# A four-layer kernel with its work around the second routing reordered, and unread matmuls on TensorE ahead of three stages

## The chip, the cores and the metric

One Trainium2 chip, one of its cores. The metric is the device time of one launch in microseconds (us); lower is better. The kernel is written in Bass: every engine has its own instruction list in program order, and the engines wait for each other on semaphores.

## What is computed

Four layers, each adding a feed-forward block to x (1024 tokens of 256 channels). Each block reads `c`, the sigmoid of x times a ratio that is made by two scans over time from inputs that don't depend on x.

```python
# cond: nf, df (forward) and nb, db (backward) are decaying sums of exp(k)*v and exp(k)
ratio = (nf + nb - ekv + euk * vf) / max(df + db - ek + euk, 1e-8)
c = sigmoid(x) * ratio * (0.8 + 0.2 * tf)
# four layers, each on its own c
x = x + ffn0(c)   # router of 8 experts, two of them per token
x = x + ffn1(c)   # router: argmax of 8, at most 128 tokens per expert, and a shared expert
x = x + ffn2(c)   # weights and activations rounded to fp8, one scale per row
x = x + ffn3(c)   # weights and activations rounded to fp8, one scale per 32 elements
# ffn1, for each of 8 experts and the shared one
h = silu(xd @ W1) * (xd @ W3);  out = gate * (h @ W2) + shared
```

## The kernel before

Tokens are worked on in tiles of 128, 8 tiles in all. The kernel runs through five stages.

1. **Layer 0's ratios and routing (0 to 70 us).** Eight scan groups (KT = 2 halves of the channels times 4 batches) are made on VectorE (DVE), summed and transposed on TensorE (PE). `route0` finds for every token its two experts and for each of T0 = 23 tiles its expert. `rank(0)` and a product of 16 small matmuls (L725) invert the table of slots.
2. **Layer 0's experts (70 to 223 us).** T0 steps of `step0`: transpose of the gathered rows `xg` (`x_turn`), gate and up products into `psA` and `psB` (`gate_up`, 512 columns, fp32), transpose of h (`h_turn`), and `down` into `psY`. Beside them DVE, ScalarE (ACT) and GpSimd (POOL) make one scan group of a later layer per step: `scan_forward` (L1332), ACT's `scale_forward`, `scan_backward` (L1340), POOL's `add_own_terms` (three additions or products, L428, L430, L433), `divide` (a reciprocal, L1346, and one product into `rbuf`, L1349), PE's `turn_group`, ACT's `keep_group`. The last of these groups, 29 to 31, end after the experts do.
3. **The second routing (223 to 252 us).** x is read back tile by tile (SyncE, L374). ACT takes its sigmoid (`sigmoid_x1`, L1143), DVE multiplies it by the ratio (`make_c`, L1411), PE transposes the product (`turn_c`) and, once ACT has copied it (`keep_cT`, L973), multiplies it by the router's weights (`score`, L619, 8 columns). `route1` on DVE is a chain of small instructions that ends in the tables of slots (L1542, L1544). In the same stage the five units of layer 2's gate and up weights are finished: DVE rounds a unit (`round_unit2`, L1740 and L1741), ACT scales it into the single buffer `wq` (`result_unit2`), PE transposes it into `psW` (`turn_unit2`, part of `psH`), and ACT copies it (`keep_unit2`).
4. **Layer 1's experts (249 to 344 us).** T1 = 16 steps of `step1`: four with the shared expert, eight experts, four shared again, gate and up with 352 columns. POOL writes c to `slots1` in the order of the experts by eight indirect DMAs (`scatter1`, L498); SyncE reads an expert's tile back into `xg` once all eight have landed (L379). Along with the steps run the 12 units of layer 3's weights (`quant3` on DVE, `abs_unit` on ACT, `unit3_result` on POOL, `turn_unit3` on PE, `keep_gu3` or `keep_down3` on ACT); POOL loads each unit into one of two buffers `raw3` (`load_unit3`, L489). `shares1` on DVE takes the exponentials of the router's scores from ACT (L1180), for a gate that is first used when experts' rows are added to x (`combine1`, L1810, from 338 us).
5. **Layers 2 and 3 (344 to 513 us).** 16 steps over x with `gate`, `up` and `down`; the first needs x rounded by DVE (L1594) and layer 2's weights split by POOL.

What orders the work around the change is written out by hand: each engine's list fixes what comes next on it, and a wait holds back all that stands behind it. `wq` and `psW` are single, so `result_unit2(u)` waits for `turn_unit2(u - 1)`, and `turn_unit2(u)` for `keep_unit2(u - 1)`. `load_unit3(i)` for i = 0 and 1 writes where the rounding arguments of units 0 to 2 of layer 2 lie, and `own`, which POOL's `add_own_terms` uses. ACT holds one set of function tables at a time: Sigmoid, Silu and Exp take an ACT_TABLE_LOAD each when the function changes.

## Time and profile before

| | |
|---|---|
| time before, median of 3 runs | 516.25 us (514.22 to 517.87) |
| the profiled execution's own time | 514.71 us |
| its span | 513.0 us |
| PE busy (matmul) | 433.3 us, 84% |
| DVE busy | 436.7 us, 85% |
| ACT, POOL busy | 256.3 us (50%), 214.5 us (42%) |
| mean granted clock of TensorE | 0.933 |
| chain that ended last | PE 54%, DVE 27%, issue 7%, ACT 5%, DMA 4%, POOL 2% |

The profile is of one execution. Times in its views are microseconds from the start of the span; the profiled execution's time is 1.7 us more than its span. [...] An fp32 matmul stands in PE's records as two, so a gate product of two matmuls is "x4", and the ends of matmuls are modelled. A bracket behind a row says how long its engine had been idle, and who ended that.

### The profile page before, as it was taken

Reading aid. Unit: us, or ns where it says so; the run is one execution under the profiler, and the core shown is the slowest. Engines: PE = TensorE matmul, PEld = TensorE weight load, DVE = VectorE, ACT = ScalarE, POOL = GpSimd, SP = SyncE. Lnnn points to the kernel's source line nnn. Section 1 sums busy time; section 2 is a strip of 40 time slices with the busy share of each in tenths; the row PEclk is TensorE's granted clock in tenths of the full one; section 3 lists DMA queues with packets and bytes.
Section 4 is the critical chain, followed back from the end, with each engine's and each line's share of the span. In section 5 each row is a group of like instructions: output and inputs, shape, how many; then the busy total and the mean of one; then the engine's idle time right before and its main releaser. Section 6 shows DMA issues by size and latency. Waiting matters only on the chain.

```text
span 513.0 us, 7427 instructions
## 1 busy us (share of the span) xinstructions
PE 433.3 (84%) x1934; PEld 284.4 (55%) x1935; DVE 436.7 (85%) x764; ACT 256.3 (50%) x495; POOL 214.5 (42%) x229
## 2 busy tenths in 40 slices
PE   0698149999999999937796899967989998999986
PEld 0587125556555565626564677644655555666654
DVE  5898977999999999977778897678898979998875
ACT  3745514444444576436672555545377856523321
POOL 3002516888998888852365456285000100000000
PEclk9889559999999999985699799998899999999999
DMA  7997301222222222259952232220000000000000
GB/s 242 450 425 293 108 22 29 41 42 42 41 41 41 40 43 41 31 129 316 403 203 72 73 112 83 84 56 0 2 0 0 1 0 1 10 10 20 11 10 20
DMA packets 21319, 46.02 MB, mean 90 GB/s; under 512 B 3041, under 2 KB 15330, under 8 KB 20770
## 3 DMA queue, kind: packets, MB, share of 16 engines
q1 hardware_dynamic: 13474, 32.02, 16.7%
q0 software_dynamic: 6672, 12.72, 11.8%
q10 hardware_dynamic: 1152, 1.05, 0.6%
q8 instruction: 8, 0.13, 0.1%
q14 instruction: 13, 0.11, 0.1%
HBM read 37.39 MB, written 9.44 MB: 91 GB/s over the span
## 4 chain that ended last, share of the span: by engine, by line
PE 54%; DVE 27%; issue 7%; ACT 5%; DMA 4%; POOL 2%; DVEq 0%; SPq 0%; ACTq 0%; POOLq 0%
PE psA L645 16%; PE psB L645 14%; PE psY L645 9%; PE psH L593 5%; DVE later L1332 4%; DVE both_b L1617 2%; DVE qs L1571 2%; PE psB L619 2%; DVE big L1590 2%; PE psX L593 1%; DMA v_cb<-side_in 1%; DVE acc L1346 1%; DVE spare L1567 1%; DMA spare<-w3q_in 1%; DVE big L1567 1%
## 5 line engine op out<-in xcount | busy, mean ns | idle before, releaser
L645 PE MATMUL psA<-big,xgT 128*128 (+3 forms) x220 | 87.3, 509 | 1.7 <-ACT xgT L980 1.6
L645 PE MATMUL psB<-big,xgT 128*128 (+3 forms) x220 | 81.8, 482 | 0.0
L645 PE MATMUL psY<-big,hT_b 128*128 (+3 forms) x280 | 67.2, 381 | 1.5 <-ACT hT_b L993 0.8
L645 PEld LDWEIGHTS psB<-big,xgT 128*128 128x128 f32 (+1 forms) x220 | 36.9, 168 | 36.3 <-issue 26.1
L980 ACT ACTIVATE xgT<-psX 128x256 f32<-128x256 f32 (+1 forms) x55 | 20.9, 380 | 69.7 <-PE psX L593 69.6
L645 PEld LDWEIGHTS psY<-big,hT_b 128*128 128x128 f32 (+1 forms) x280 | 50.3, 190 | 8.1 <-issue 1.5
L645 PEld LDWEIGHTS psA<-big,xgT 128*128 128x128 f32 (+1 forms) x220 | 34.8, 173 | 25.1 <-issue 16.4
L576 POOL TENSOR_TENSOR v_cb<-ek,ratio (+1 forms) x16 | 11.1, 711 | 79.3 <-ACT ek L1286 78.5
L1346 DVE RECIPROCAL acc<-acc 128x256 f32<-128x256 f32 x24 | 41.8, 1740 | 2.7 <-POOL acc L428 2.7
L461 POOL DMA_INDIRECT x_sum<-y_b,spare x23 | 36.8, 1599 | 12.7 <-ACT y_b L1068 7.5
L1340 DVE TENSOR_TENSOR_SCAN acc<-decay,later,spare 128x256 f32<-128x256 f32 x48 | 33.4, 738 | 1.6 <-ACT spare L964 0.8
L593 PEld LDWEIGHTS psX<-ident,xg 128*128 128x128 f32 x110 | 14.7, 145 | 35.2 <-issue 24.6
L593 PE MATMUL psX<-ident,xg 128*128 128x128 f32 x110 | 22.1, 283 | 13.5 <-DVE xg L1594 6.7
L986 ACT ACTIVATE both_b<-psA 128x512 f32<-128x512 f32 (+1 forms) x39 | 21.1, 542 | 22.7 <-PE psA L645 22.2
L443 POOL DMA_INDIRECT xg<-c_rows,token_of x23 | 23.5, 1023 | 20.2 <-PE psB L749 7.0
L1617 DVE TENSOR_TENSOR both_b<-both_b,psB 128x512 f32<-128x512 f32 (+1 forms) x39 | 23.3, 599 | 9.1 <-PE psB L645 8.9
L964 ACT ACTIVATE spare<-later,rest 128x512 f32<-128x512 f32 x24 | 17.4, 723 | 24.3 <-DVE later L1332 24.2
L420 POOL DMA_INDIRECT r<-gu_in,idx x10 | 10.2, 1017 | 45.7 <-DMA x_sum<-r 43.0
L645 PE MATMUL psB<-r,xgT 128*128 128x512 f32 x64 | 29.0, 595 | 0.0
L645 PE MATMUL psA<-r,xgT 128*128 128x512 f32 x64 | 29.0, 595 | 0.0
L428 POOL TENSOR_TENSOR acc<-acc,ratio 128x256 f32<-128x256 f32 x24 | 26.2, 1090 | 5.9 <-DVE acc L1340 5.3
L593 PE MATMUL psH<-ident,both_b 128*128 128x128 f32 x140 | 23.4, 286 | 5.8 <-DVE both_b L1617 4.3
(285 smaller groups left out, 1027.1 us busy)
## 6 DMA issues: line engine op xcount, KB each, us to landing
big<-w_in SPq DMA_DIRECT2D x3, 4096.0 KB, 26.8
big<-w_in SPq DMA_DIRECT2D x6, 704.0 KB, 12.4
spare<-w3q_in POOLq DMA_DIRECT2D x12, 256.0 KB, 3.0
big<-w_in SPq DMA_DIRECT2D x3, 768.0 KB, 14.2
big<-w_in SPq DMA_DIRECT2D x6, 352.0 KB, 4.2
big<-w_in SPq DMA_DIRECT2D x3, 384.0 KB, 5.3
x_tok<-x_in SPq DMA_DIRECT2D x1, 1024.0 KB, 9.3
slots<-r SPq DMA_DIRECT2D x1, 1024.0 KB
```

Of the source, the lines that this page charges most:

```text
L428: pool.tensor_tensor(acc[:, 1, :], acc[:, 1, :], row(ratio, j), ALU.add).then_inc(own_den_added, 1)
L443: pool.indirect_dma_start(out=xg[:, :], out_offset=None, in_=c_rows0, in_offset=bass.IndirectOffsetOnAxis(ap=token_of[:, t:t + 1].bitcast( ...
L461: pool.indirect_dma_start(out=x_sum, out_offset=bass.IndirectOffsetOnAxis(ap=sum_row[:, t:t + 1].bitcast(U32), axis=0), in_=y_b[:, :], in_ ...
L593: return pe.transpose(dst, src, ident[0:rows, 0:rows])
L645: mm = pe.matmul(ps, a, b, start=(i == 0), stop=(i == len(terms) - 1))
L964: act.activation(forward_part[:, :, :], forward[:, :, 0:TIME], ACT.Copy, scale=col(rest, j))\
L980: act.activation(dst[:, :, :], psX[:, :, :], ACT.Copy).then_inc(S.xT_sb, 1)
L986: act.activation(dst[:, 0:F], psA[:, 0:F], ACT.Silu, scale=scale).then_inc(S.silu_sb, 1)
L1332: dve.tensor_tensor_scan(forward[:, i, :], d, x, 0.0, ALU.mult, ALU.add).then_inc(fwd_scanned, 1)
L1340: dve.tensor_tensor_scan(acc[:, i, TIME - 1::-1], d, forward_part[:, i, TIME - 1::-1], forward[:, i, TIME:TIME + 1], ALU.mult, ALU.add).th ...
L1346: link(dve.reciprocal(acc[:, 1, :], acc[:, 1, :]))
L1617: return tt(dst[:, 0:F], src[:, 0:F], psB[:, 0:F], ALU.mult)
```

## The change

Three kinds of edit.

**Unread matmuls.** A helper `keep_busy` issues matmuls into a part of `psH` whose result nobody reads: four of 512 columns before the first `x_turn` of layer 0's experts (behind the wait for layer 0's weights, ahead of the wait for the routing), eight of 256 columns between `turn_unit2(1)` and `turn_unit2(2)`, and two of 352 columns before the first `x_turn` of layer 2.

**The stage of the second routing.** On DVE `round_unit2` of units 0 and 1 stands between `scan_forward(31)` and `divide(30)`, unit 2 before `divide(31)`, unit 3 where unit 1 was, and only unit 4 after the last `make_c`. On PE `turn_unit2` of units 1 and 2 stands before the first `turn_c`, and `turn_group(31)` after the last `score`. ACT follows: the results of units 1 and 2 come before the sigmoids, four sigmoids run ahead of the first `keep_cT` and not three, and units 3 and 4 are what is left behind it. POOL loads the first two units of layer 3 once the scans have ended and units 0 to 2 are rounded, then scatters five tiles, not four, before its first `unit3_result`, and three before its second, none after it.

**The exponentials and the shares of layer 1.** The Exp on ACT stands after `step1(3)`, no longer before `step1(1)`, and `shares1` on DVE after `quant3(3)`, no longer after `quant3(0)`. (In layer 0, DVE's wait for the first sigmoids also stands a few instructions later.)

Line numbers in rows of the changed kernel are its own (L1332 is L1347 there, L1740 is L1752, L986 is L995).

TensorE, from the last `down` of layer 0's experts to the first transposes of c (`rbuf` is a scan group, `wq` a unit of layer 2's weights, `v_cb` the tile of c); "-" is before, "+" is now:

```order
 L645 MATMUL psY<-big,hT_b 128x256
-L593 MATMUL psA<-ident,rbuf 128x128 x4
-L593 MATMUL psH<-ident,wq 128x128 x4
-L593 MATMUL psA<-ident,rbuf 128x128 x2
+L593 MATMUL psA<-ident,rbuf 128x128 x2
+L593 MATMUL psH<-ident,wq 128x128 x4
+L593 MATMUL psA<-ident,rbuf 128x128 x2
+L593 MATMUL psH<-ident,wq 128x128 x4
+L745 MATMUL psH<-ratio,ident 128x256 x8
+L593 MATMUL psH<-ident,wq 128x128 x4
 L593 MATMUL psA<-ident,v_cb 128x128 x2
```

Three units and not one are transposed ahead of c, with the eight unread matmuls among them, and one scan group fewer.

VectorE at the same place, before (`later` and `acc` are the scans, `r` with `spare` is a unit's rounding, `v_cb` is c):

```order
L1332 SCALAR_TENSOR_TENSOR later<-decay,r 128x257
L1346 RECIPROCAL acc<-acc 128x256
L1349 SCALAR_TENSOR_TENSOR rbuf<-acc 128x256
L1340 SCALAR_TENSOR_TENSOR acc<-decay,later,spare 128x256 x2
L1740 SCALAR_TENSOR_TENSOR r<-spare,r 128x512
L1741 SCALAR_TENSOR_TENSOR r<-spare,r 128x512
L1346 RECIPROCAL acc<-acc 128x256
```

And now:

```order
L1347 SCALAR_TENSOR_TENSOR later<-decay,r 128x257
L1752 SCALAR_TENSOR_TENSOR r<-spare,r 128x512
L1753 SCALAR_TENSOR_TENSOR r<-spare,r 128x512
L1752 SCALAR_TENSOR_TENSOR r<-spare,r 128x512
L1753 SCALAR_TENSOR_TENSOR r<-spare,r 128x512
L1361 RECIPROCAL acc<-acc 128x256
L1364 SCALAR_TENSOR_TENSOR rbuf<-acc 128x256
L1355 SCALAR_TENSOR_TENSOR acc<-decay,later,spare 128x256 x2
L1752 SCALAR_TENSOR_TENSOR r<-spare,r 128x512
L1753 SCALAR_TENSOR_TENSOR r<-spare,r 128x512
L1361 RECIPROCAL acc<-acc 128x256
```

Two more units are rounded ahead of the last two divisions.

ScalarE ahead of the second step of layer 1's experts, before (`big` is the last unit kept, `r` the router's scores, `both_b` the Silu, `hT_b` the first h):

```order
L1077 ACTIVATE big<-psH 128x2x256
L1180 ACT_TABLE_LOAD
L1180 ACTIVATE r<-r 128x64
L1148 ACTIVATE xg<-v_cb 128x256
L993 ACTIVATE hT_b<-psH 128x256
L995 ACTIVATE hT_b<-psH 96x128
L986 ACT_TABLE_LOAD
L986 ACTIVATE both_b<-psA 128x352
```

And now the same place, then the place two steps later to which the Exp has gone:

```order
L1086 ACTIVATE big<-psH 128x2x256
L1164 ACTIVATE xg<-v_cb 128x256
L1002 ACTIVATE hT_b<-psH 128x256
L1004 ACTIVATE hT_b<-psH 96x128
L995 ACTIVATE both_b<-psA 128x352
```

```order
L1194 ACTIVATE r<-psH 128x4x128
L1251 ACT_TABLE_LOAD
L1251 ACTIVATE r<-r 128x64
L1002 ACTIVATE hT_b<-psH 128x256
L1004 ACTIVATE hT_b<-psH 96x128
L1082 ACTIVATE spare<-spare 128x512
L995 ACT_TABLE_LOAD
L995 ACTIVATE both_b<-psA 128x352
```

Both table loads go with the Exp; their number stays the same.

The diff, cut to its core:

```diff
@@ -489,6 +489,7 @@
                 pool.dma_start(raw3[:, i, :], w3q_in[bass.ds(u, 1), :, :].rearrange("a p c -> (a p) c"))\
                     .then_inc(ld_raw3[i], 16)
 
+            pool.wait_ge(own_added, LAYERS * GROUPS)
             for i in range(2):
                 pool.wait_ge(w2_rounded, i + 2)
                 load_unit3(i, i)
@@ -515,15 +516,14 @@
                 return pool.tensor_tensor(half(w, 0), remainder, half(remainder, 1), ALU.subtract)
 
             pool.wait_ge(routed, 2)
-            for t in range(TILES // 2):
+            for t in range(TILES // 2 + 1):
                 scatter1(t)
             unit3_result(0, 0)
             load_unit3(2, 0)
-            for t in range(TILES // 2, TILES - 1):
+            for t in range(TILES // 2 + 1, TILES):
                 scatter1(t)
             unit3_result(1, 1)
             load_unit3(3, 1)
-            scatter1(TILES - 1)
             unit3_result(2, 0)
             load_unit3(4, 0)
 
@@ -739,7 +739,13 @@
                 e = pe.value_load(eid[0:1, bass.ds(t, 1)], min_val=0, max_val=E - 1)
                 return lambda j, n: [w2_0[0:n, j, bass.ds(e, 1), :].rearrange("p a f -> p (a f)")]
 
+            def keep_busy(ps, moving, n):
+
+                for _ in range(n):
+                    pe.matmul(ps, ident[:, :], moving, start=True, stop=True)
+
             pe.wait_ge(ld_w0, 48)
+            keep_busy(psH[:, 0:F0], w1_0[:, 0, 0, :], 4)
             pe.wait_ge(routed, 1)
             x_turn(S0, 0, slots_in(S0), first=True)
             gate_up(S0, 0, F0, *w0(0), first=True)
@@ -777,10 +783,13 @@
             step0(T0 - 1, lambda: turn_group(T0 + GROUPS - 3), last=True)
             h_turn(S0, T0 - 1, h_b, F0)
             down(S0, T0 - 1, hT_b, F0, wd0(T0 - 1))
-            for j in range(T0 + GROUPS - 2, LAYERS * GROUPS - 1):
-                turn_group(j)
+            assert LAYERS * GROUPS == T0 + GROUPS + 1
+            turn_group(T0 + GROUPS - 2)
             turn_unit2(0, first=True)
-            turn_group(LAYERS * GROUPS - 1)
+            turn_group(T0 + GROUPS - 1)
+            turn_unit2(1)
+            keep_busy(psH[:, 0:TIME], ratio[:, 0, :], 8)
+            turn_unit2(2)
 
 
             def turn_unit3(u):
@@ -824,14 +833,13 @@
                 if t == 5:
                     x_turn(S1, 0, shared, first=True)
             score(1, TILES - 1)
-            turn_unit2(1)
+            turn_group(LAYERS * GROUPS - 1)
             rank(1)
             pe.wait_ge(ld_shared1, 16 * 3)
             gate_up(S1, 0, F1, *w1e(0), first=True)
-            turn_unit2(2)
+            turn_unit2(3)
             x_turn(S1, 1, shared)
-            for u in (3, 4):
-                turn_unit2(u)
+            turn_unit2(4)
 
             def step1(t, e_in, e_down, ready, unit=None, rest=None, first=False, last=False):
 
@@ -906,6 +914,7 @@
                 gate(t + 1, then)
                 down(S23, t - 1, before[5], before[0], before[3], first=first)
 
+            keep_busy(psH[:, 0:F1], w1_1[:, 0, 0, :], 2)
             x_turn(S23, 0, tile_ready, first=True)
             pe.wait_ge(wq_kept, U2 + U3 + 3)
             pe.wait_ge(w2_split, U2 + 1)
@@ -1122,8 +1131,10 @@
             keep_hT(S0, T0 - 1, hT_b, F0)
             keep_y(S0, T0 - 1, T0 - 1, col(share_of, T0 - 1))
             scale_forward(LAYERS * GROUPS - 1)
-            for j in range(T0 + GROUPS - 2, LAYERS * GROUPS - 1):
+            def keep_late_group(j):
                 keep_group(j, j, j - (LAYERS - 1) * GROUPS)
+
+            keep_late_group(T0 + GROUPS - 2)
 
             def result_unit2(u):
 
@@ -1137,6 +1148,11 @@
 
             act.preload_act_table_set("sigmoid_and_others")
             result_unit2(0)
+            keep_unit2(0)
+            result_unit2(1)
+            keep_late_group(T0 + GROUPS - 1)
+            keep_unit2(1)
+            result_unit2(2)
 
             def sigmoid_x(t, semaphore, n):
                 act.wait_ge(semaphore, n)
@@ -1151,33 +1167,26 @@
             def sigmoid_x1(t):
                 sigmoid_x(t, x_summed[t], 16)
 
-            for t in range(2):
+            for t in range(4):
                 sigmoid_x1(t)
-            keep_unit2(0)
-            keep_group(LAYERS * GROUPS - 1, LAYERS * GROUPS - 1, GROUPS - 1)
-            sigmoid_x1(2)
+            keep_unit2(2)
             for t in range(TILES):
                 keep_cT(1, t)
-                if t + 3 < TILES:
-                    sigmoid_x1(t + 3)
+                if t + 4 < TILES:
+                    sigmoid_x1(t + 4)
                 if t == 2:
                     copy_x1(0)
                 elif t == 5:
                     keep_xT(S1, 0, first=True)
-            result_unit2(1)
+            keep_late_group(LAYERS * GROUPS - 1)
+            result_unit2(3)
             copy_x1(1)
-            keep_unit2(1)
-            result_unit2(2)
             silu(S1, 0, silu_b, F1, first=True)
-            keep_unit2(2)
-            result_unit2(3)
+            keep_unit2(3)
+            result_unit2(4)
             keep_xT(S1, 1)
             abs_unit(U2, wt[0], wt_m)
-            keep_unit2(3)
-            result_unit2(4)
             keep_unit2(4)
-            act.wait_ge(exps_in, 2)
-            act.activation(rt1[:, 10, :, :], rt1[:, 8, :, :], ACT.Exp, scale=-1.0).then_inc(exps_out, 1)
 
             def keep_gu3(i):
 
@@ -1236,6 +1245,12 @@
             step1(1, lambda: keep_gu3(0), copy=3, first=True, rounds=rounds(0))
             for t in range(2, AHEAD):
                 step1(t, lambda: keep_gu3(t - 1), rounds=rounds(t - 1))
+
+            def exps1():
+                act.wait_ge(exps_in, 2)
+                act.activation(rt1[:, 10, :, :], rt1[:, 8, :, :], ACT.Exp, scale=-1.0).then_inc(exps_out, 1)
+
+            exps1()
             step1(AHEAD, lambda: keep_gu3(AHEAD - 1), rounds_first=rounds(AHEAD - 1), rounds=rounds(AHEAD))
             keep_gu3(AHEAD)
             step1(AHEAD + 1, lambda: keep_gu3(AHEAD + 1), keep=lambda: keep_y1(AHEAD, None), rounds=rounds(AHEAD + 1))
@@ -1653,13 +1668,14 @@
             link(dve.tensor_copy(idx2f[:, :], idx2[:, :]))
             link(tt(idx2f[:, :], idx2f[:, :], row_no[:, :], ALU.add))
             dve.tensor_copy(idx2[:, :], idx2f[:, :]).then_inc(idx2_set, 1)
-            dve.wait_ge(sig_done, 1)
             for b in range(1, BATCH):
                 scan_group0(KT * b)
                 divide_group0(KT * b - 1)
                 scan_group0(KT * b + 1)
                 divide_group0(KT * b)
                 dve.wait_ge(grp_kept, KT * b)
+                if b == 1:
+                    dve.wait_ge(sig_done, 1)
                 for i in range(TILES // BATCH):
                     make_c(0, c0, sig0, TILES // BATCH * (b - 1) + i)
             divide_group0(GROUPS - 1)
@@ -1729,10 +1745,6 @@
                     group_and_h0(layer * GROUPS + g, g)
                 steps.leave(g1 - g0)
             assert T0 == (LAYERS - 1) * GROUPS - 1
-            scan_forward(LAYERS * GROUPS - 1, ek_z[:, GROUPS - 1, :], ekv_z[:, GROUPS - 1, :])
-            divide(LAYERS * GROUPS - 2)
-            scan_backward(LAYERS * GROUPS - 1)
-
             def round_unit2(u):
 
                 dve.wait_ge(wq_abs, u + 1)
@@ -1740,15 +1752,20 @@
                 link(stt(b, m, LEAST_ROUND, b, ALU.max, ALU.add))
                 stt(b, m, LEAST_ROUND, b, ALU.max, ALU.subtract, reverse1=True).then_inc(w2_rounded, 1)
 
-            round_unit2(0)
+            scan_forward(LAYERS * GROUPS - 1, ek_z[:, GROUPS - 1, :], ekv_z[:, GROUPS - 1, :])
+            for u in range(2):
+                round_unit2(u)
+            divide(LAYERS * GROUPS - 2)
+            scan_backward(LAYERS * GROUPS - 1)
+
+            round_unit2(2)
             divide(LAYERS * GROUPS - 1)
             for t in range(TILES):
                 dve.wait_ge(sig_done, 1 + t + 1)
                 make_c(1, c_tok, sig, t)
                 if t == 3:
-                    round_unit2(1)
-            for u in range(2, U2):
-                round_unit2(u)
+                    round_unit2(3)
+            round_unit2(4)
 
             def quant3(u, i, pair, read, meanwhile):
 
@@ -1782,8 +1799,7 @@
 
             for t in range(AHEAD):
                 quant3(t, t % 2, t // 2, U2 + t - 1 if t > 1 else None, lambda: h1_and_y(t))
-                if t == 0:
-                    shares1()
+            shares1()
             quant3(AHEAD, AHEAD % 2, AHEAD // 2, U2 + AHEAD - 1, lambda: None)
             for t in range(AHEAD, AHEAD + 2):
                 quant3(t + 1, (t + 1) % 2, (t + 1) // 2, U2 + t, lambda: h1_and_y(t))
```

## Rows read from the trace of the kernel before

**Rows 1.** The chain that ended last: start us, us, what

```profile
72.21 3.78 PE psA L645 x4
...
80.36 1.72 PE psA L645 x4
...
258.03 1.28 ACT L1180
...
260.34 1.28 ACT L986
```

**Rows 2.** Windows: us, busy of PE, PEld, DVE, ACT, POOL, PEclk, DMA share, GB/s

```profile
53.00:54.00 1.00, 0.25 (x3) 0.15 (x2) 1.00 (x2) 1.00 (x2) 0.69 (x2) 0.80 0.63 203
77.00:78.00 1.00, 1.00 (x3) 0.27 (x2) 0.00 (x0) 0.95 (x2) 0.00 (x0) 0.76 0.00 0
227.00:228.00 1.00, 0.00 (x0) 0.00 (x0) 0.79 (x1) 0.00 (x0) 0.92 (x3) 0.84 1.03 118
236.00:248.00 12.00, 11.06 (x54) 10.26 (x52) 8.92 (x21) 7.51 (x22) 1.21 (x2) 0.50 1.03 373
251.00:252.00 1.00, 1.00 (x4) 0.61 (x3) 0.92 (x4) 0.47 (x1) 0.13 (x1) 0.72 1.05 411
```

**Rows 3.** The timeline of PE: start us, us, instruction, idle time before it

```profile
33.68 1.06 PE L619 MATMUL psB<-gw,hT_b 128*128 128x8 f32 x8 [0.40 <-ACT hT_b L973]
...
47.27 0.59 PE L700 MATMUL psY<-ratio,ident 128*128 128x256 f32 x2
...
70.99 0.66 PE L593 MATMUL psX<-ident,xg 128*128 128x128 f32 x2 [4.66 <-DMA xg<-c_rows,token_of]
...
229.48 0.69 PE L593 MATMUL psA<-ident,rbuf 128*128 128x128 f32 x2 [6.23 <-DVE rbuf L1349]
234.04 1.11 PE L593 MATMUL psH<-ident,wq 128*128 128x128 f32 x4 [3.87 <-ACT wq L1135]
...
235.71 0.63 PE L593 MATMUL psA<-ident,v_cb 128*128 128x128 f32 x2
...
244.69 1.72 PE L619 MATMUL psB<-gw,hT_b 128*128 128x8 f32 x8
...
248.59 2.69 PE L645 MATMUL psA<-big,xgT 128*128 128x352 f32 x4
...
283.97 1.09 PE L593 MATMUL psH<-ident,wq 128*128 128x128 f32 x4 [6.14 <-ACT r L1185]
```

**Rows 4.** The timeline of DVE

```profile
78.62 0.69 DVE L1617 TENSOR_TENSOR both_b<-both_b,psB 128x512 f32<-128x512 f32 x1 [3.41 <-PE psB L645]
...
227.21 1.75 DVE L1346 RECIPROCAL acc<-acc 128x256 f32<-128x256 f32 x1 [2.69 <-POOL acc L428]
...
230.77 1.15 DVE L1740 SCALAR_TENSOR_TENSOR r<-spare,r 128x512 f32<-128x512 bf16 x1
...
242.05 0.68 DVE L1740 SCALAR_TENSOR_TENSOR r<-spare,r 128x512 f32<-128x512 bf16 x1
...
259.62 0.22 DVE L1424 TENSOR_REDUCE rs<-r 128x8 f32<-128x64 f32 x1 [2.84 <-ACT r L1180]
...
264.25 0.68 DVE L1571 TENSOR_REDUCE qs<-spare 128x16 f32<-128x512 f32 x1
...
274.44 0.68 DVE L1571 TENSOR_REDUCE qs<-spare 128x16 f32<-128x512 f32 x1
...
352.85 0.95 DVE L1851 SCALAR_TENSOR_TENSOR big<-psB,x_scale,big 128x704 f32<-128x704 f32 x1 [0.51 <-PE psB L645]
```

**Rows 5.** The timeline of POOL

```profile
251.87 1.01 POOL L498 DMA_INDIRECT slots<-v_cb,slot_w  x1 [7.54 <-DVE slot_r L1544]
...
258.53 0.60 POOL L489 DMA_DIRECT2D spare<-w3q_in  x1
```

**Rows 6.** Line L489, the loads of layer 3's units, from issue to landing

```profile
DMA to landing us min/median/max: 2.8/3.0/6.7
```

**Rows 7.** The timeline of ACT, at the start of layer 2

```profile
351.34 0.85 ACT L986 ACTIVATE big<-psA,x_scale 128x704 f32<-128x704 f32 x1
```

## The prediction

> **What bounds the kernel now.** I read the page first: matmuls on TensorE and work on DVE share the chain that ended last, 54% and 27%. So the question at each of the changed places is which of the two is late there, and the page's busy shares don't answer it. Then I read four views.
>
> The chain [rows 1] passes through both places where something is to be had. At 72.21 the first gate product of layer 0 takes 3.78 us; the same four records take 1.72 us at 80.36. At 258.03 and 260.34 it passes through two table loads of 1.28 us, for the Exp and for the Silu behind it.
>
> The windows [rows 2] give the clock. [...] A window in which it changed dates the change: 0.76 in 77 to 78 means that half speed ended at 77.5, 0.72 in 251 to 252 that it ended at 251.6; 0.80 in 53 to 54 is a fall at 53.6 and 0.84 in 227 to 228 one at 227.7.
>
> PE's timeline [rows 3] says what the engine did before. Full speed came 5.3 us after the product at 72.21 began and 3.0 us after the one at 248.59. The fall at 227.7 came 4.4 us after PE had gone idle (6.23 us before 229.48, so at 223.3); the one at 53.6 came 5.8 us after the last sum of 256 columns (47.27 to 47.86), with transposes and scores between. PE is idle from 66.3 to 70.99 (4.66 us). The eight tiles of the second routing take from 235.71 to 246.4, 1.18 us each with one x_turn and a last score. DVE's timeline [rows 4] shows it waiting for PE at 78.62 (3.41 us), for POOL at 227.21 (2.69 us) and for the Exp at 259.62 (2.84 us).
>
> **Place 1, four matmuls of 512 columns before layer 0's experts.** One costs 3.78 / 2 = 1.9 us at half speed and 1.72 / 2 = 0.86 at full speed [rows 1]. They start at 66.3. If full speed comes after 3.0 us, 1.6 are done and 2.4 follow in 2.1: 5.1 us in all. If it comes after 5.3, 2.8 are done and the rest takes 1.0: 6.3. I take the middle, 5.7, so x_turn starts at 72.0, 1.0 late. From its start to the gate product's are 1.2 us now, some 1.0 at full speed; gate and up then take 2 x 1.72 = 3.4, and end at 76.5. DVE's h, at 78.62 now, starts at 76.6: 2.0 us gained (2.6 and 1.4 at the ends). DVE had been idle since 75.2, so it isn't late then, and the steps behind are a chain of PE and DVE that moves with it. Unfavourable end: the clock stays low until the matmuls and the product are over; then x_turn comes at 66.3 + 7.6 = 73.9 and 2.9 us are lost.
>
> **Place 2, up to the scores.** DVE idles for 2.69 us before the division at 227.21. Into that go four rounding instructions of 0.68 us (242.05) up to 1.15 (230.77, with POOL at its additions) [rows 4]: 2.8 to 4.6 us. I take 3.6, so division 30 starts 0.9 late. Two units' rounding leaves the stretch behind the last make_c; that stretch was hidden by PE's scores and is worth nothing. The late division puts the first c at some 236 instead of 235.1.
>
> PE gets group 30 some 2.2 us after that division starts, at 230.3, then turns it (0.7) and unit 1 (1.1, as at 234.04 [rows 3]), and begins the eight matmuls at 232.1. Each is half of those above, 0.95 or 0.43 us. By the same two delays they take 5.0 to 6.2 us; with 5.6, and 0.45 for unit 2, the first turn_c starts at 238.2, 2.5 us later than now. This is the price, and c's 0.9 us is hidden under it. What it buys: at full speed the scores of two tiles take 1.06 us at 33.68 against 1.72 at 244.69 [rows 3], and transposes take half; I take 0.7 us a tile for 1.18. But nothing wide follows, and by the two falls full speed lasts 4.4 to 5.8 us from the last wide matmul. With 5.1, less the unit's 0.45, 6.6 tiles are done; 1.4 tiles, the x_turn and the last score follow at half speed in some 2.1. The scores end at 238.2 + 4.7 + 2.1 = 245.0 against 246.4: 1.4 gained. Ends: full speed to the end and early, 2.8 gained; never, 8 x 0.95 = 7.6 for the matmuls and 10.7 for the tiles, 4.5 lost. route1 and its 5 us of small instructions are unchanged, so the slots are known at 250.4, not 251.8.
>
> **Place 2, behind the scores.** The Exp and its two loads leave the chain, and with them DVE's 2.84 us at 259.62. Alone that and the 1.4 would be 4.2. What is late next is POOL. Its first load goes out at 258.53, behind four scatters and a product that began at 251.87 [rows 5], so a scatter is about 1.3. With five scatters from 250.4 it goes out at 258.4, no earlier than now. It lands in 2.8 to 6.7 us [rows 6]; I take 4, as layer 1's weights still load beside it. quant3(2), at 264.25 now [rows 4], then starts at 262.4, 1.9 earlier, and DVE, ready near 260, waits. Before quant3(4) come shares1 (0.7, three small instructions, which used to be done by then) and the Exp on ACT behind its keep_gu3(2), with 1.28 + 0.26; the load of the third unit hides part. I put quant3(4) at 272.8 for 274.44: 1.6 us gained, with place 2's 1.4 inside it and not beside it. The hidden half: the Silu's table load falls in a stretch in which ACT waits for DVE. PE's 6.14 us of idleness before 283.97 [rows 3] hang on quant3(4) and stay, 1.6 us earlier. The scatters that end sooner take away PE's short wait for xg, which this counts. Ends: scores 2.8 early give 3 us, scores 4.5 late cost 3.8.
>
> **Place 3, two matmuls before layer 2.** They take 1.2 us in a gap of 2.2, so they delay nothing. Where they keep the clock up, the first product is faster by some 1.5 us. But DVE's h at 352.85 also needs the Silu, which ends at 352.19 [rows 4, 7]: at most 0.6. I take 0.3, between nothing and that. The moved wait for the first sigmoids and the earlier unit loads change nothing that is waited for.
>
> **The sum.** 2.0 + 1.6 + 0.3 = 3.9 us. Against the profiled execution, 514.71 (span 513.0 and 1.7 around it), that is 510.8. That execution lies 1.54 us below the median, 516.25, so the median comes to 512.3. About 1% (5 us) is what a measurement of this kernel can tell from no change.
>
> [...] Rows show the rounding at 1.15 us beside POOL's additions and 0.68 without them [rows 4]. [...]
>
> **Rivals.**
> [...]
> 2. The clock stays up through scores and the first product of layer 1. For it: the 5.8 us at 53.6. Against it: twelve busy microseconds at 0.50 didn't raise it [rows 2]. The scores end 2.8 early, the product is 1.3 faster, place 1 at its good end 2.6: 2.6 + 3.5 + 0.6 = 6.7, so 509.5.
> 3. POOL takes all at place 2: the load lands after 6.7 us, quant3(2) starts at 265.1, as now, and shares1 comes on top; 0.5 lost. With 1.4 from place 1: 515.3.
> 4. Slower: the eight matmuls are pure delay. It decides if the clock rises so late that it falls back before a few tiles are done: scores 4.5 late, 3.8 us at quant3(4), less 2.0 from place 1: 518.1. From 2.5 us of lateness on, place 2 eats place 1.
>
> **Chances.** Forecast 0.45, rivals 0.10, 0.20, 0.15 and 0.10. The range goes from 508.5 (rival 2, less 1 us, as three runs of before spread over 3.65) to 517.0, which leaves out most of rival 4. Faster by over 1% is under 511.1: rival 2 and a third of the forecast's cases, 0.37. Slower by over 1% is beyond 521.4: both bad ends together, 0.08. The rest, 0.55, is within 1%.
>
> **What would show it.** PEclk reaches 1.0 before the first gate product, which takes 1.72 us; DVE's L1617 there starts near 76.6. The eight matmuls take 5 to 6.2 us, turn_c starts near 238 and the last score ends near 245 (counted in times of before, less 2.0). PEclk falls in the tiles' stretch; if it holds, rival 2. DVE waits for a load of L489 at quant3(2) and no longer for Exp. PE's idle 6 us before a unit's transposes remain. The forecast is wrong if the first stage starts no earlier, if scores end later than 246.4 less place 1's gain, or if the idle 6 us shrink.

## The result and the profile after

The changed kernel takes 508.8 us (median of 4, 507.55 to 509.64) where the kernel before took 517.06 in the same series: ratio 0.9848, 95% interval [0.9817, 0.9878]. Measured again on another chip it was 509.59 against 515.64, ratio 0.9875 [0.9834, 0.9916]. By the ratios 6.4 to 7.9 us are gained (6.1 and 8.3 by the medians), where the sum forecast 3.9. The profiled execution took 508.51 us, its span is 506.8 us (513.0 before), its mean clock 0.952 (0.933).

The windows, for [rows 2] (us; busy of PE, PEld, DVE, ACT, POOL; PEclk, DMA share, GB/s). PEclk is the mean granted clock of TensorE in the window, as a share of full speed. Read in windows of 0.1 us it is 0.50 or 1.00 in all fourteen profiles, and something between only in the window of a change (for the 0.76 of [rows 2]: 0.50 in 77.0 to 77.4, 1.00 in 77.6 to 78.0):

```profile
69.00:70.00 1.00, 1.00 (x4) 0.33 (x3) 1.00 (x2) 0.00 (x0) 0.00 (x0) 0.87 0.00 0
70.00:71.00 1.00, 0.44 (x4) 0.22 (x2) 0.93 (x5) 0.38 (x1) 0.50 (x1) 1.00 0.00 0
233.00:243.00 10.00, 8.40 (x63) 7.13 (x62) 7.01 (x19) 6.36 (x19) 0.17 (x1) 1.00 0.98 355
243.00:244.00 1.00, 0.51 (x10) 0.51 (x11) 0.53 (x3) 0.98 (x3) 0.00 (x0) 0.67 1.05 405
343.00:360.00 17.00, 13.71 (x90) 8.13 (x91) 15.28 (x37) 9.04 (x17) 6.17 (x8) 1.00 0.01 1
```

Full speed is there before the first gate product of layer 0 (it begins at 70.78). It holds through all eight tiles of the scores and falls at 243.3; twelve microseconds of that stretch stood at 0.50 before. (The clock held so long in this profile and in three others; in the rest it fell sooner, as told below.) The last row has 1.00 through the first 17 us of layer 2.

PE, for [rows 3]:

```profile
63.13 0.49 PE L725 MATMUL psB<-spare 128*128 128x46 bf16 x8 [0.65 <-DVE spare L1491]
63.44 6.56 PE L745 MATMUL psH<-big,ident 128*128 128x512 f32 x8
69.84 0.38 PE L593 MATMUL psX<-ident,xg 128*128 128x128 f32 x2
70.78 1.98 PE L645 MATMUL psA<-big,xgT 128*128 x4 [0.56 <-ACT xgT L989]
...
228.89 5.70 PE L745 MATMUL psH<-ratio,ident 128*128 128x256 f32 x16
...
240.48 1.18 PE L619 MATMUL psB<-gw,hT_b 128*128 128x8 f32 x8
...
279.30 1.09 PE L593 MATMUL psH<-ident,wq 128*128 128x128 f32 x4 [7.63 <-ACT r L1194]
...
341.97 0.58 PE L593 MATMUL psX<-ident,xg 128*128 128x128 f32 x2
```

The four matmuls are x8 and the eight x16, so one in fp32 is two records; the bf16 matmuls of L725 are one each (two rows of x8 for the 16). The four take 6.4 us, up to the x_turn at 69.84, and the gate product behind them 1.98 instead of 3.78 [rows 1]. The eight take 5.5, up to the turn at 234.43. But the first row is the surprise: the last L725 pair, ahead of every place that I costed, ran at 65.85 before.

DVE, for [rows 4]:

```profile
21.59 0.69 DVE L1382 TENSOR_TENSOR_SCAN acc<-decay,ek 128x256 f32<-128x256 f32 x1
...
74.77 0.69 DVE L1632 TENSOR_TENSOR both_b<-both_b,psB 128x512 f32<-128x512 f32 x1 [2.27 <-ACT both_b L995]
...
222.07 2.18 DVE L1752 SCALAR_TENSOR_TENSOR r<-spare,r 128x512 f32<-128x512 bf16 x1
224.29 1.09 DVE L1753 SCALAR_TENSOR_TENSOR r<-spare,r 128x512 f32<-128x512 bf16 x1
225.30 1.74 DVE L1361 RECIPROCAL acc<-acc 128x256 f32<-128x256 f32 x1
...
241.69 0.22 DVE L1542 COPY r<-psB 128x64 f32<-128x64 f32 x1 [1.43 <-PE psB L619]
...
259.23 0.69 DVE L1586 TENSOR_REDUCE qs<-spare 128x16 f32<-128x512 f32 x1 [2.09 <-DMA spare<-w3q_in]
...
269.21 0.22 DVE L1439 TENSOR_REDUCE rs<-r 128x8 f32<-128x64 f32 x1 [0.89 <-ACT r L1251]
269.47 0.20 DVE L1565 RECIPROCAL rs<-rs 128x8 f32<-128x8 f32 x1
269.70 1.51 DVE L1566 TENSOR_TENSOR rs<-rs 128x8 f32<-128x8 f32 x1
271.25 0.69 DVE L1586 TENSOR_REDUCE qs<-spare 128x16 f32<-128x512 f32 x1
```

The scan at 21.59 follows on the instruction ahead of it without a wait. Before, the same scan stood at 22.93 and had waited for the sigmoids of ACT:

```profile
22.93 0.69 DVE L1367 TENSOR_TENSOR_SCAN acc<-decay,ek 128x256 f32<-128x256 f32 x1 [1.28 <-ACT ratio L1040]
```

Of the last four rows above the first three are `shares1` at its new place, and the fourth is quant3(4). It comes at 271.25, only 3.2 us earlier than before, though route1 came 4.75 us earlier (241.69 for 246.44).

### The profile page after: what moved, and what is told of

The parts are those of the page before. It is cut to its first block, busy times and chain, and to the rows that moved or that the text cites. A ratio compares the mean times of both kernels' runs of the same rounds, so it can differ in the third digit from the quotient of the medians.

```text
span 506.8 us, 7484 instructions
## 1 busy us (share of the span) xinstructions
PE 437.7 (86%) x1962; PEld 285.9 (56%) x1963; DVE 437.6 (86%) x764; ACT 255.3 (50%) x495; POOL 214.2 (42%) x229
## 3 DMA queue, kind: packets, MB, share of 16 engines
q10 hardware_dynamic: 1152, 1.05, 0.6%
## 4 chain that ended last, share of the span: by engine, by line
PE 52%; DVE 31%; issue 7%; DMA 3%; ACT 3%; POOL 2%; DVEq 1%; SPq 0%; ACTq 0%; POOLq 0%
PE psA L645 14%; PE psB L645 13%; PE psY L645 9%; PE psH L593 5%; DVE later L1347 4%; DVE qs L1586 2%; PE psH L745 2%; DVE big L1605 2%; DVE both_b L1632 2%; DMA spare<-w3q_in 2%; PE psB L619 1%; PE psX L593 1%; DVE big L1582 1%; DVE big L1609 1%; DVE spare L1582 1%
## 5 line engine op out<-in xcount | busy, mean ns | idle before, releaser
L645 PE MATMUL psA<-big,xgT 128*128 (+3 forms) x220 | 83.2, 489 | 1.7 <-ACT xgT L989 1.6
L645 PEld LDWEIGHTS psA<-big,xgT 128*128 128x128 f32 (+1 forms) x220 | 33.6, 168 | 23.5 <-issue 13.8
L576 POOL TENSOR_TENSOR v_cb<-ek,ratio (+1 forms) x16 | 10.9, 698 | 78.2 <-ACT ek L1301 76.8
L461 POOL DMA_INDIRECT x_sum<-y_b,spare x23 | 36.8, 1600 | 12.8 <-ACT y_b L1077 7.6
L995 ACT ACTIVATE both_b<-psA 128x512 f32<-128x512 f32 (+1 forms) x39 | 21.1, 542 | 23.6 <-PE psA L645 23.1
L428 POOL TENSOR_TENSOR acc<-acc,ratio 128x256 f32<-128x256 f32 x24 | 26.2, 1091 | 6.7 <-DVE acc L1355 6.1
```

The lines of the kernel that those rows point to most:

```text
L428: pool.tensor_tensor(acc[:, 1, :], acc[:, 1, :], row(ratio, j), ALU.add).then_inc(own_den_added, 1)
L461: pool.indirect_dma_start(out=x_sum, out_offset=bass.IndirectOffsetOnAxis(ap=sum_row[:, t:t + 1].bitcast(U32), axis=0), in_=y_b[:, :], in_ ...
L645: mm = pe.matmul(ps, a, b, start=(i == 0), stop=(i == len(terms) - 1))
L995: act.activation(dst[:, 0:F], psA[:, 0:F], ACT.Silu, scale=scale).then_inc(S.silu_sb, 1)
```

## The experiments

Each run is a kernel with one edit. I read each by stages, from one profile: **A** start of the span to the last L725 pair; **B** from there to DVE's first h of layer 0 (74.77 above); **C** from DVE's last h of layer 0 to route1's COPY (241.69); **D** from there to quant3(4) (271.25); **E** to quant3(8); **F** to the end of the span. The stretch between B and C, layer 0's experts, was 140.0 to 140.9 us in all fourteen profiles.

| kernel | A | B | C | D | E | F | span | median | ratio to before |
|---|---|---|---|---|---|---|---|---|---|
| before | 65.8 | 12.8 | 27.6 | 28.0 | 21.9 | 216.7 | 513.0 | 516.25 | |
| changed | 63.1 | 11.6 | 26.5 | 29.6 | 20.3 | 215.2 | 506.8 | 508.80 | 0.9848 |
| changed, again | 62.7 | 11.4 | 26.1 | 30.0 | 20.1 | 215.2 | 506.0 | 509.59 | 0.9875 |
| sigmoid wait back | 66.1 | 11.0 | 27.0 | 30.6 | 20.7 | 216.3 | 512.6 | 511.64 | 0.9913 |
| before + wait moved | 63.5 | 12.2 | 27.5 | 33.8 | 22.1 | 216.5 | 516.0 | 513.59 | 0.9969 |
| no first four | 63.8 | 12.9 | 27.2 | 30.2 | 20.2 | 215.1 | 509.8 | 511.94 | 0.9919 |
| no eight | 63.3 | 10.8 | 28.7 | 29.7 | 20.4 | 216.4 | 509.9 | 511.58 | 0.9919 |
| no last two | 63.4 | 11.4 | 26.5 | 33.0 | 20.4 | 216.6 | 511.3 | 511.98 | 0.9923 |
| no unread at all | 63.1 | 13.7 | 29.0 | 28.9 | 20.2 | 217.7 | 512.8 | 514.59 | 0.9977 |
| Exp back | 63.2 | 10.4 | 27.4 | 26.7 | 21.2 | 215.0 | 504.7 | 507.07 | 0.9827 |
| scatters back | 64.4 | 11.0 | 27.0 | 30.2 | 19.4 | 215.2 | 507.8 | 509.93 | 0.9885 |
| one unit ahead | 63.7 | 10.8 | 30.6 | 29.0 | 19.7 | 215.1 | 509.7 | 511.52 | 0.9923 |
| last weights late | 63.8 | 11.1 | 26.2 | 28.6 | 20.7 | 216.4 | 507.0 | 508.39 | 0.9848 |
| weights and table | 63.4 | 11.2 | 27.4 | 29.3 | 19.8 | 215.1 | 507.0 | 509.04 | 0.9849 |

Each ratio is to the kernel before as measured in the same series. The intervals are 0.002 to 0.004 to either side, 1 to 2 us. Undoing one of the four parts (the wait, the four, the eight, the two) gives a ratio clear of the changed kernel's first, but not of its second, so the sizes of the parts come from the stages, which are one profile a kernel. A stage of the same edit repeats within 1 us or so, except D.

### The sigmoid wait, put back and moved alone

```
+            dve.wait_ge(sig_done, 1)
             for b in range(1, BATCH):
...
-                if b == 1:
-                    dve.wait_ge(sig_done, 1)
```

> The changed kernel with one thing undone: DVE waits for the first sigmoids ahead of its whole loop over the batches again, as in the kernel before. Theory A (the wait held up the front of the kernel): DVE waits for ACT's sigmoid for about 1.3 us near 22 us, the last pair of L725 ends near 65.8 us instead of 63.1, TensorE's granted clock falls near 23 us, and the time is 2.7 us above that of the changed kernel (508.8, so about 511.5; ratio to before about 0.990). Theory B (the step of the prediction: the wait holds up nothing that is waited for): L725 ends near 63.1 as in the changed kernel, and the time stays at 508.8 (ratio 0.985).

Measured 511.64 us, ratio 0.9913 [0.9881, 0.9946]. DVE waits again:

```profile
23.17 0.69 DVE L1382 TENSOR_TENSOR_SCAN acc<-decay,ek 128x256 f32<-128x256 f32 x1 [1.27 <-ACT ratio L1049]
...
66.07 0.49 PE L725 MATMUL psB<-spare 128*128 128x46 bf16 x8 [0.65 <-DVE spare L1491]
```

The clock falls to 0.50 near 23 us and returns near 30, and L725 runs where it did before. Theory A holds, with one addition. Before, DVE had three more short waits in this stretch that the changed kernel has not or has shorter:

```profile
30.17 0.42 DVE L1383 SCALAR_TENSOR_TENSOR rbuf<-psX,spare 128x256 f32<-128x256 f32 x1 [0.45 <-PE psA L593]
...
37.73 0.42 DVE L1378 SCALAR_TENSOR_TENSOR spare<-psH,spare 128x256 f32<-128x256 f32 x1 [0.47 <-ACT spare L1030]
...
48.17 0.42 DVE L1378 SCALAR_TENSOR_TENSOR spare<-psH,spare 128x256 f32<-128x256 f32 x1 [0.60 <-ACT spare L1030]
```

With the wait put back they are there again (0.44, 0.47 and 0.59). With the 1.28 they are 2.8 us, of which 0.2 is left in the changed kernel. The smaller waits don't all hang on the moved wait, though. In seven of the twelve profiles with the wait moved the last of them is still 0.56 to 0.60 us, and with the scatters back all three are there (0.61, 0.47 and 0.60). In the same seven the clock fell between 21 and 25 us, and A is 63.2 to 64.4, against 62.7 to 63.4 in the other five; so the clock is a small part. On average A is 63.45 with the wait moved and 65.96 without.

The same move, alone, in the kernel before:

> The kernel before with one thing moved alone: DVE's wait for the first sigmoids goes behind the first batch's group work. Theory A: L725's last pair ends near 63.1 us instead of 65.85, everything behind comes as much earlier, and the time falls by 2.7 us (ratio about 0.995, near 514.3 for a median of 517.06). Theory B (the prediction's step): no change, ratio 1.000. In between: the front gains 2.7 us and a later stage that waits for a transfer or for a colder TensorE gives a part back, ratio 0.996 to 0.999.

Ratio 0.9969 [0.994, 0.9998], between the two theories. L725 came at 63.52, 2.3 us earlier, yet the profiled run was 3 us longer than before. Stage D is 5.8 us longer. Of it 1.8 us are lost before quant3(1), a stretch in which full speed came back 7.9 us after route1's COPY (5.2 before) and was gone again from 254.9 to 258.3. The other 3.9 us are lost between quant3(3) and quant3(4), where DVE waits 4.95 us for PE instead of 1.02, and PE itself had waited for the rows of a tile:

```profile
272.50 0.69 PE L593 MATMUL psX<-ident,xg 128*128 128x128 f32 x2 [3.03 <-DMA xg<-slots]
```

Before, this x_turn waited 0.50 us. The last scatter was issued 1 us earlier than before (265.38 for 266.32), but SP's read of the slots behind it went out at 270.17 instead of 268.91. The twelve times spread from 511.5 to 518.4, those of the kernel before in the same series (23) from 513.4 to 517.9. That the long ones are this wait is argued from the one profile and not shown.

### The unread matmuls, all and one group at a time

```
-            keep_busy(psH[:, 0:F0], w1_0[:, 0, 0, :], 4)
...
-            keep_busy(psH[:, 0:TIME], ratio[:, 0, :], 8)
...
-            keep_busy(psH[:, 0:F1], w1_1[:, 0, 0, :], 2)
```

> The changed kernel without its unread matmuls (the four, the eight and the two), all else as it is; nothing of what is computed is left out. The prediction's sizes: 2.0 us back at place 1, 1.4 at the scores and 0.3 at place 3, so 3.7 us over the changed kernel (near 512.5, ratio to before about 0.992). The two profiles read side by side: 1.1 us back at place 1 (DVE's h behind the first gate product near 75.9 instead of 74.8), about 0.9 at the scores, and 0.6 to 2 at place 3, where the clock of the changed kernel also stays up for the second gate product: 2.6 to 4.0 us. Rival 4 of the prediction (they are pure delay at the scores): the scores end earlier without them and the time is at or below that of the changed kernel, 508.8.

514.59 us, ratio 0.9977 [0.9958, 0.9996]: by the ratios 5.3 to 6.6 us over the changed kernel, more than either sum allowed. B is 13.7, C 29.0 and F 217.7.

> The changed kernel without the four unread matmuls ahead of layer 0's experts alone. By the prediction's working this costs 2.0 us (DVE's h behind the first gate product near 76.8 instead of 74.8). By the two profiles side by side it costs 1.1 us, since in the changed kernel h waits for the Silu and its table load of 1.28 us and no longer for the product. If neither holds and the earlier clock was there anyway (a warm TensorE from the earlier front), it costs nothing and the first gate product takes 1.7 to 2.0 us without them too.

Ratio 0.9919 [0.9891, 0.9948]. The gate product is cold again (70.17, 3.77 us) and B is 12.9. Over all runs B is 11.1 with the four (10 runs) and 12.9 without (4 runs): they are worth 1.8 us. My 1.1 from two profiles had compared a kernel with its clock up at 23 us and one without, and B is longer where it was up: 11.4 against 10.9 with the four, 13.7 against 12.6 without. Like for like the four are worth 1.8 to 2.3.

> The changed kernel without the eight unread matmuls ahead of the second routing's scores alone. From the kernel without all three groups, where the scores ended 2.5 us later relative to the last product of layer 0: 2.5 us back at route1 (near 244.2 instead of 241.7), which at quant3(4) is 2 us or less since a load is waited for in between; 1.5 to 2.5 us slower than the changed kernel. By the prediction's own terms, 1.4 us plus the 0.9 of the rounding that they hide: at most 2.3, and PE would begin the first turn_c 2.5 us earlier. Rival (pure delay): faster than the changed kernel.

Ratio 0.9919 [0.9887, 0.9951], C 28.7. With both kernels that round two units ahead and have no eight, C is 28.9; with the eight it is 26.8 on average (9 runs, 26.1 to 27.4); before and with the wait moved alone it is 27.5. So the eight are worth 2.1 us, the rounding ahead of the division costs 1.4, and 0.7 is left. The average of 26.8 hides two cases. In four profiles (both of the changed kernel, no last two, last weights late) the clock held through the tiles, and C is 26.1 to 26.5. In the other five it fell within them, and C is 27.0 to 27.4, 0.3 below before. The row of the last score, 1.18 us at 240.48 above, is 1.71 us long in these five. With the Exp back:

```profile
240.05 1.71 PE L619 MATMUL psB<-gw,hT_b 128*128 128x8 f32 x8
```

The price of the eight is small, as PE's rows in the kernel without unread matmuls show:

```profile
233.94 1.12 PE L593 MATMUL psH<-ident,wq 128*128 128x128 f32 x4 [3.02 <-ACT wq L1143]
235.46 0.69 PE L593 MATMUL psA<-ident,v_cb 128*128 128x128 f32 x2 [0.40 <-DVE v_cb L1423]
```

PE waits 3.02 us there for ACT's unit 2. Counted from the last h of layer 0 (216.99 there, 215.17 in the changed kernel), the first turn_c starts after 18.5 us without the eight and 19.7 with them. They delay the tiles by 1.2 us here and not by 5.5; over all profiles it is 18.2 and 18.5 us without them and 18.5 to 19.7 with them, 0.9 us on average.

> The changed kernel without the two unread matmuls ahead of layer 2 alone. The prediction: 0.3 us slower (0 to 0.6), since DVE's h waits for the Silu as well. What the kernel without all three groups suggests: 1.5 to 2.5 us slower, because the granted clock then also falls during the products of the next tiles (in the kernel before it fell at 346.9 and again at 360.8), which the prediction did not count. If the first holds, h (L1867 in the changed kernel at 347.85) comes 0.3 later and everything behind it too; if the second, the distance from that h to the end of the program is longer by over 1 us.

Ratio 0.9923 [0.9894, 0.9952], but 3 us of its profile are a load that DVE waited for in D (4.16 us at quant3(2)), which has nothing to do with the edit. F is 216.6. F is 216.9 without the two (4 runs) and 215.5 with them (10 runs, seven of them at 215.0 to 215.2): 1.4 us. This kernel's windows show where:

```profile
345.00:349.00 4.00, 3.44 (x13) 1.62 (x13) 3.42 (x10) 2.84 (x7) 3.28 (x6) 0.57 0.00 0
359.00:363.00 4.00, 4.00 (x19) 2.32 (x18) 3.56 (x12) 2.41 (x5) 0.00 (x0) 0.57 0.00 0
```

The clock is down twice, at the first gate product and at the third, 14 us later, as before the change. With the two matmuls it was down from 338.9 to 342.3 in the changed kernel, under the unread matmuls, and then stayed up. So the two took 2.5 us (339.44 to 341.97) and not 1.2.

The three of the ten with F at 216.3 to 216.4 are another case: there the clock didn't fall near 339 at all, but for 3.4 us near the end. With the last weights late:

```profile
336.00:346.00 10.00, 7.21 (x38) 4.14 (x36) 7.92 (x19) 5.04 (x14) 9.04 (x12) 1.00 0.00 0
499.00:502.00 3.00, 3.00 (x10) 2.43 (x10) 0.36 (x1) 0.60 (x1) 0.00 (x0) 0.50 0.00 0
```

The kernel without any unread matmuls had that late fall too, beside its two early ones, which is 1.1 us of its 217.7. Like for like the two matmuls are worth 1.3 to 1.5 us.

### The rounding, the scatters and the Exp

One unit's rounding ahead of division 30 instead of two:

```
-            for u in range(2):
-                round_unit2(u)
+            round_unit2(0)
...
-            round_unit2(2)
+            for u in (1, 2):
+                round_unit2(u)
```

(and ACT keeps group 30 before it scales unit 1).

> The changed kernel with one unit's rounding instead of two ahead of division 30; the second unit is rounded behind that division, with the third (ACT keeps group 30 before it scales the second unit). In the changed kernel the second unit's pair took 2.18 and 1.09 us beside POOL's additions, and they 1.83 us instead of 1.33. [...]

Ratio 0.9923 [0.9896, 0.9949]; C is 30.6, 4 us more. POOL's additions of the changed kernel, and then of this one:

```profile
221.27 1.61 POOL L461 DMA_INDIRECT x_sum<-y_b,spare  x1 [3.06 <-ACT y_b L1077]
222.31 1.34 POOL L428 TENSOR_TENSOR acc<-acc,ratio 128x256 f32<-128x256 f32 x1
222.99 1.83 POOL L430 TENSOR_TENSOR spare<-ratio,v_cb 128x256 f32<-128x256 f32 x1
224.90 0.98 POOL L433 TENSOR_TENSOR acc<-acc,spare 128x256 f32<-128x256 f32 x1
```

```profile
222.01 1.70 POOL L461 DMA_INDIRECT x_sum<-y_b,spare  x1 [3.71 <-ACT y_b L1077]
223.13 1.34 POOL L428 TENSOR_TENSOR acc<-acc,ratio 128x256 f32<-128x256 f32 x1
223.81 1.34 POOL L430 TENSOR_TENSOR spare<-ratio,v_cb 128x256 f32<-128x256 f32 x1
225.23 0.63 POOL L433 TENSOR_TENSOR acc<-acc,spare 128x256 f32<-128x256 f32 x1
```

With no rounding of DVE beside them L430 takes 1.34 us instead of 1.83 and L433 0.63 instead of 0.98, and the pair of DVE beside them took 2.18 + 1.09 us where the pair ahead of it took 0.66 + 0.69. So both engines' instructions were longer beside each other here; the cause the rows don't show. But it isn't POOL that made the division late. The reciprocal waits for L428 alone, which took 1.34 us in both kernels; in the changed kernel it starts behind DVE's own second unit. The division came 4.2 us after the start of the last scan instead of 5.1, so 0.9 earlier; here it waited 2.25 us for L428, and POOL had issued its y scatter 0.7 later. The price is elsewhere. Unit 1 was rounded at 228.06 instead of 222.07, PE waited 3.88 us for it, the eight began at 232.24 instead of 228.89, and the clock fell at 242.2, before the last tiles. The second unit's place ahead of the division, dear as it is, is what lets the eight run early.

```
-            for t in range(TILES // 2 + 1):
+            for t in range(TILES // 2):
                 scatter1(t)
...
-            for t in range(TILES // 2 + 1, TILES):
+            for t in range(TILES // 2, TILES - 1):
                 scatter1(t)
...
             load_unit3(3, 1)
+            scatter1(TILES - 1)
```

> The changed kernel with POOL's scatters at their old places (four, three and the last one behind the load of the fourth unit) instead of five and three. Theory A (what the run of the kernel before with the moved sigmoid wait shows: PE waited 3.03 us at 272.5 for the rows of tile 4, read behind the last scatter, where the kernel before waited 0.50): here too the last scatter lands about 5 us later, PE waits 1 to 4 us for xg of tile 4 in some of the executions, and the times scatter over 5 us or more, median 0.5 to 3 us above the changed kernel. Theory B (the prediction: only 0.5 us hangs on it, and the earlier first load gains as much): within 0.5 us of the changed kernel, and the spread as narrow as its 2 us.

Ratio 0.9885 [0.9856, 0.9914], times 507.98 to 511.44, and PE doesn't wait for xg in the profile. The scatters' order is not told from nothing; theory A is not borne out here.

The Exp and the shares back at their old places:

```
             keep_unit2(4)
+            act.wait_ge(exps_in, 2)
+            act.activation(rt1[:, 10, :, :], rt1[:, 8, :, :], ACT.Exp, scale=-1.0).then_inc(exps_out, 1)
...
-            exps1()
...
+                if t == 0:
+                    shares1()
-            shares1()
```

> The changed kernel with the Exp on ACT and the three share instructions on DVE at their old places, behind the unit work and ahead of the second tile. The prediction: they cost DVE 2.84 us of waiting at their old place, of which a load for quant3(2) hides part; moved, 1.6 us are gained at quant3(4), the 1.4 of the scores among them, so the move itself is worth little. Theory A: DVE waits about 3 us for the Exp again, but the load of quant3(2) is then waited for less (2.09 us now), and shares1 no longer stands before quant3(4) (0.89 of waiting and 1.9 of work there), so quant3(4) comes up to 1 us earlier or up to 1 us later, and the time is within 1 us of the changed kernel. Theory B: the move is what the change gained behind the scores, and undone it costs 2 us or more.

507.07 us, ratio 0.9827 [0.9792, 0.9862], the fastest of all, 2.5 us below the changed kernel on the same chip (their intervals overlap). D + E is 47.9. In seven other kernels (both measurements of the changed one, and those with the wait or the scatters back or without the four, the eight or all) it is 49.1 to 51.3, 50.1 on average; in the three that round or load otherwise it is 48.7 to 49.4, and 53.4 in the one with the late load. DVE and ACT at the old place:

```profile
251.64 1.28 ACT L1191 ACT_TABLE_LOAD   x1
```

```profile
253.22 0.22 DVE L1436 TENSOR_REDUCE rs<-r 128x8 f32<-128x64 f32 x1 [0.70 <-ACT r L1191]
...
268.46 0.68 DVE L1583 TENSOR_REDUCE qs<-spare 128x16 f32<-128x512 f32 x1
```

DVE waits 0.70 us and not the 2.84 of before: with the units finished early, ACT reaches the Exp at 251.64, where it had got there at 258.03 [rows 1]. And the shares cost nothing, since DVE would else wait for the load of quant3(2). Quant3(4) comes 2.8 us earlier than in the changed kernel, by the three rows from 269.21 that are gone (0.89 of waiting, 1.9 of work). Of the work 1.51 us is one product of 8 columns, L1566. Before the change the same product took 0.17; in the changed kernel it ends with an instruction of POOL beside it, which ends at 271.19:

```profile
260.11 0.17 DVE L1551 TENSOR_TENSOR rs<-rs 128x8 f32<-128x8 f32 x1
```

```profile
270.14 1.05 POOL L515 TENSOR_TENSOR ratio<-big 128x512 f32<-128x512 f32 x1
```

It is 1.51 us in the second measurement of the changed kernel as well, so by these rows 1.3 us of what the move loses hang on this meeting with POOL. Theory A is right that the move isn't the gain, but its 1 us was too little: the move loses 2.2.

### Loads and a table

```
-            for e0, e1 in ((1, 2), (2, 3), (3, 5), (5, 7), (7, 9)):
+            for e0, e1 in ((1, 2), (2, 3), (3, 5), (5, 7)):
...
                 load_slots(S1, slots1, t, AHEAD + t)
+            load_w1(7, 9)
```

> The changed kernel with the loads of layer 1's last two experts (2.2 MB of 8.7) issued behind the second load of slots instead of with the others. Theory A (layer 1's weights and not POOL's order set when unit 2's load lands: the queues move about 400 GB/s without a gap from 238 to 258 us): the stretch of full transfers ends about 5 us earlier, the scatters and the unit's load land sooner, DVE's wait before quant3(2), 2.09 us, goes, and with it the spread of that wait (4.16 us in one run); 1 to 2 us faster than the changed kernel. Theory B (POOL's issue sets it): the wait stays and the time too. Price if the late weights collide with the gathers and unit loads near 266 to 272: PE or DVE waits for a DMA there, up to 3 us slower.

Ratio 0.9848 [0.9813, 0.9883], 1.2 us below the changed kernel by medians, not to be told apart. The mechanism is there. Windows of the changed kernel, and then of this one:

```profile
252.00:254.00 2.00, 2.00 (x10) 1.45 (x10) 1.90 (x4) 0.46 (x1) 1.67 (x3) 1.00 1.04 413
256.00:258.00 2.00, 2.00 (x8) 1.35 (x8) 1.11 (x2) 1.65 (x5) 1.68 (x2) 1.00 1.04 401
```

```profile
252.00:254.00 2.00, 2.00 (x11) 1.43 (x9) 1.90 (x4) 0.00 (x0) 1.97 (x3) 1.00 0.50 189
256.00:258.00 2.00, 2.00 (x8) 1.24 (x7) 1.76 (x4) 1.19 (x4) 1.53 (x2) 1.00 0.32 117
```

With the queues less full, POOL's load issued at 253.94 is waited for 0.17 us instead of 2.09. But the next load is then waited for 1.48 us: most of the wait has only moved.

> As the run with the last weights late, and with the Silu's table loaded on ACT behind the first Exp instead of at the first Silu of layer 0. In the changed kernel DVE's h there waits 2.27 us until the Silu behind a table load of 1.28 us is done, 0.3 us behind the last up product. If the load alone holds h back, it starts 0.2 to 0.4 us earlier (with the same first Fori behind) and the time falls by as much against the run with the late weights; if the products end last, nothing changes there.

Ratio 0.9849 [0.9812, 0.9886]. DVE's h now waits for PE's up product and comes 0.2 us earlier behind the gate product (3.81 us for 3.99). In the whole it shows nothing.

> The changed kernel itself once more, on the chip of the three runs below, since the runs so far show its parts worth more than it was: each of them (the sigmoid wait, the first four, the eight, the last two) cost 3.3 to 3.9 us by ratio when undone, with 1 to 2.9 us by their profiles. Theory A (the first measurement is right): ratio 0.985 again. Theory B (it was a lucky chip or too few runs, and the parts are worth what the profiles show): ratio 0.987 to 0.989.

Ratio 0.9875 [0.9834, 0.9916], within both theories; the profile, 506.0 us, repeats the first by stages.

## Why the prediction was right and where it was wrong

The range held the time, and the direction was right, but the likeliest case, within 1%, was not what came. That the range held is in part luck: its lower end, 0.3 us below the first median, was set by rival 2, and 2.5 us of the gain came from a place that I had put at nothing. Averaged over the kernels with and without each part, the stages sum to 2.5 (A) + 1.8 (B) + 0.7 (C) - 0.2 (D + E) + 1.4 (F) = 6.2 us, as it is from profile to profile. The forecast had 0, 2.0, 1.4, 0.2 and 0.3 at these places.

- **The failed step: "The moved wait for the first sigmoids ... change nothing that is waited for".** It is the largest part of the gain, 2.5 us: 1.3 in the wait itself, the rest in up to three smaller ones behind it, which varied. I had looked at DVE's waits at the three places only.
- **Place 1**: x_turn 1.1 us late (69.84 for 68.73 without the four; 1.0 forecast), the gate product warm, 1.8 gained for 2.0. The four took 6.4 us for 5.7. Right in kind and size.
- **Place 2, scores**: the rounding cost 1.4 and division 30 came 1.8 late (0.9 forecast), since the four instructions took 4.5 us for the 3.6 that I took. The first rival's chance of 0.10 has no run behind it: the rows show DVE's rounding 1.9 us longer beside POOL's additions (2.18 + 1.09 for 0.68 each), and in the changed kernel's profile the division no longer waited for POOL. The eight took 5.5 us (5.6), and turn_c came 2.8 late in times of before (2.5). Of it only 1.2 is the eight's, and 1.6 the rounding's, which I had put as hidden under theirs. The clock held to the end of the tiles in four of nine profiles, as in rival 2, and fell within them in five, as forecast (at 237.4 with the Exp back). C is 26.3 on average in the four and 27.2 in the five, so 1.2 or 0.3 are gained, for 1.4; even rival 2's case gave less than its 2.8.
- **Behind the scores**: "The Exp and its two loads leave the chain" is true of the old place and wrong as a gain. The size, 0.2 beside the 1.4, came out near (-0.2), from two terms that I hadn't: with the units finished early ACT and DVE get on faster (2.0 gained, in the one profile with the Exp back; the scatters and loads are not split off), and the shares stand unhidden ahead of quant3(4) (2.2 lost). I had counted them at 0.7; they took 1.9, and DVE waited 0.89 ahead of them. PE's idle 6.14 us grew to 7.63; in the run with the Exp back it is 6.11.
- **Place 3**: mis-sized. The two took 2.5 us and not 1.2, and I bounded the gain by the first h (0.6). The second fall, at 360.8 before, is gone as well, and that is not hidden: 1.4 for 0.3.
- Rivals 3 and 4 did not come: DVE did wait for the load, 2.09 us, but quant3(2) began at 259.23, 5.0 us earlier than before, and without the eight the kernel is slower.

Open: why D varies by 3 us with the same code (29.6, 30.0, and 33.0 with an edit far behind it), beyond that a load or a read of slots lands late in a stretch where the queues move 400 GB/s without a gap; and the Exp back together with the late weights, which wasn't tried.

## What to carry to other kernels

Read every wait of the engine on which an edit takes a wait away, the early and small ones too: a wait of 1.3 us on DVE, far ahead of the places that the change is about, was worth 2.5 with the smaller ones behind it. Unread matmuls paid here where PE would wait anyhow, and what they give is counted to the end of the next layer's first tiles, not to the first product. When an edit empties an engine, look again at the moves that were meant to get round its being full: here the units finished early had already cut DVE's wait for the Exp from 2.84 to 0.70 us, and moving the Exp lost 2.2 us. A small instruction at a new place can cost many times its own length: DVE's product of 128x8 took 1.51 us with an instruction of POOL beside it, for 0.17 at its old place.
